# The shared expert as 16 token tiles among the routed experts

## Chip, cores and metric

One core of a Trainium2 chip runs the whole kernel. The metric is the device time of one execution in microseconds (us), a median of runs.

## What is computed

A transformer layer of 2048 tokens (2 sequences of 1024) and width 512: a modulated layer norm, causal attention with 16 heads, a second modulated layer norm that gives `h`, and a mixture of experts on `h`. Every token picks 6 of 64 routed experts of hidden width 352; each expert takes at most 128 tokens. A shared expert of hidden width 704 is applied to all tokens. Cut to the part that matters:

```
scores = softmax(h @ gate_w.T);  topk_w, topk_idx = top_k(scores, 6)
for each expert e, its first 128 tokens:  d = (silu(h @ w_gate[e]) * (h @ w_up[e])) @ w_down[e]
y = sum over the 6 picks of topk_w * d
y = y + (silu(h @ sh_gate.T) * (h @ sh_up.T)) @ sh_down.T
x = x + gb * y
```

## The kernel before

The program is a row of blocks; a block ends for all engines together. The first blocks (modulation, first norm, attention up to 610 us) are the same in both kernels. Two blocks concern the change.

**Routing block** (lines 966 to 1331, 614 to 958 us). It goes over four groups of 512 tokens, on every engine the same `step`. TensorE: output projection of the attention (L1036), transposes of it (L1075), transposes of `h2`, the second norm's result (L1086), logits (L1095), positions in the experts' lists (L1103 to L1108). VectorE: `normalize` (L1186), the choice of six experts and the place of each pick (L1253 to L1314). GpSimd: 24 indirect transfers for each group that scatter (token, weight) entries into `slot_dram` (L1016). Between these, TensorE does the shared expert of the group before: `gate_up` (L1051) in eleven chunks of twelve matmuls, 128 hidden units against 512 tokens, each value split in a rounded high part and a low rest (F32R) and three products of the parts, and `down` (L1062) in F32 against resident `sd`. VectorE adds the result to the rows `xs` (L1180, L1183), which SP stores to `out`. After the last group its shared expert runs alone, while the last scatters land and the slots are read back (L1005, L1330). Expert 0's weights are loaded into `first_w` meanwhile (L1002).

**Experts' block** (lines 1384 to 1577, from 963 us to the end). 64 steps, written as loops of four (`UNROLL`). Expert `e` has a list of 128 tokens. SP loads its weights, 2.1 MB in three transfers (L938, L939, L941), into one of four buffers, as soon as the product of the expert four before is done. GpSimd gathers its token rows from `h2_dram` (L961), four experts ahead, and later adds its weighted result to `out` by an indirect transfer that accumulates (L1408). Two experts can share a token, so an add waits for the landing of the add before it (L1406). TensorE's step: `half(e, 0)` (gate), transposes of the hidden values of `e - 1` (L1445), transposes of the rows of `e + 1` (L1425), `half(e, 1)` (up), `down(e - 1)` (L1458; F32R parts, nine matmuls). `half` (L1432) waits for all three transfers of its expert.

The engines' order is the program's; waits are on semaphores (`wait_ge`), written out by hand.

Of the kernel before, what the change touches and what calls it, by code (L numbers as in the profile page):

```python
# [22 lines left out]
P = 128  # L23
F32 = mybir.dt.float32
F32R = mybir.dt.float32r
BF16 = mybir.dt.bfloat16
U32 = mybir.dt.uint32
# [19 lines left out]
FS = 2 * F  # L47
SC = -(-FS // P)
SR = FS - (SC - 1) * P
# [35 lines left out]
def build(nc, x, wqkv, bqkv, wo, bo, gatew, wgu, wd, shgu, shd, c, wmod, out):  # L85
# [9 lines left out]
    with ExitStack() as ctx:  # L95
# [26 lines left out]
        tok_id = sb("tok_id", [P, GT])  # L122
# [60 lines left out]
        with nc.Block() as block:  # L183
# [33 lines left out]
            def _(pool):  # L217
                nc.gpsimd.iota(iota_e[:, :], [[1, E]], base=0, channel_multiplier=0,
                               allow_small_or_imprecise_dtypes=True).then_inc(const_g, 1)
                nc.gpsimd.iota(tok_id[:, :], [[P, GT]], base=0, channel_multiplier=1,  # L220
# [579 lines left out]


        NW = KD * 2 * F
        WORDS = NW + FC * D
        GU_W = KD * (2 * SC - 1) * P
        HOT_W = GT * TOPK * E
        late_a = sb("late_a", [P, 4 * GN + 2 * HOT_W])
        late_b = sb("late_b", [P, 2 * KD * GN + KD * D])
        slot_tok = sb("slot_tok", [P, E], U32)
        get_idx = [sb(f"get_idx{u}", [P, 1], U32) for u in range(UNROLL)]
        carve = Arena(late_a, 4 * GN + 2 * HOT_W).carve  # L810
        hot = carve([P, GT, TOPK * E]).rearrange("p t (k e) -> p t k e", e=E)
        hot_pos = carve([P, GT, TOPK * E]).rearrange("p t (k e) -> p t k e", e=E)
        silu = carve([P, 2, GN])
        x_mod = carve([P, 2, D])
        after_routing = Arena(late_a, 2 * HOT_W)
        slots = after_routing.carve([P, E, 2])
        xe = [after_routing.carve([P, D]) for _ in range(UNROLL)]
        carve = Arena(late_b, 2 * KD * GN + KD * D).carve
        oT = carve([P, 2 * KD, GN])
        woT = carve([P, KD, D])  # L820
        first_w = late_b[:, 0:WORDS]
# [3 lines left out]
        xs = sb("xs", [P, NT, D], scope=scope)  # L825
        sgu_parts = [sb(n, [P, KD * (2 * SC - 1), P], F32R, scope) for n in ("sgu_hi", "sgu_lo")]
        h2T_parts = [sb(n, [P, KD, GN], F32R, scope) for n in ("h2T_hi", "h2T_lo")]
        words3 = 11 * 1024
        carve = Arena(sb("arena3", [P, words3], scope=scope), words3).carve
        gw = carve([P, KD, E])  # L830
        sd = carve([P, SC, D])
        yT = carve([P, KD, GN])
        h2 = yT.rearrange("p k (t x) -> p (k t x)", x=P).rearrange("p (t d) -> p t d", d=D)
        h2T = carve([P, KD, GN])
        guS = carve([P, SC, GN])

        sgu_raw = [late_a[:, 0:GU_W // 2], guS.rearrange("p f t -> p (f t)")[:, 0:GU_W // 2]]
# [7 lines left out]
        lsub = carve([P, GT, E])  # L845
        lexp = carve([P, GT, E])
        lsum = carve([P, GT])
        lrec = carve([P, GT])
        top = sb("top", [P, GT, 8], scope=scope)
# [12 lines left out]
        PAIR = 2  # L862
        OUT_ORDER = (2, 3, 0, 1)
# [3 lines left out]
        get_ready = sem("get_ready")  # L867
        xe_in = [sem(f"xe_in{u}") for u in range(UNROLL)]
        xt_mm = sem("xt_mm")
        w_in = [sem(f"w_in{u}") for u in range(UNROLL)]  # L870
# [3 lines left out]
        oT_in = sem("oT_in")  # L874
        sgu_in = [sem("sgu_in0"), sem("sgu_in1")]
        sgu_hi = sem("sgu_hi")
        sgu_lo = sem("sgu_lo")
        h2_hi = sem("h2_hi")
        h2_lo = sem("h2_lo")
        x3_in = [sem("x3_in_first"), sem("x3_in_rest")]  # L880
# [3 lines left out]
        y_act = sem("y_act")  # L884
        y_dve = sem("y_dve")
# [8 lines left out]
        h2t_act = sem("h2t_act")  # L894
        h2t_dve = sem("h2t_dve")
# [7 lines left out]
        gu_mm = sem("gu_mm")  # L903
        gu_silu = sem("gu_silu")
        gu_done = sem("gu_done")
        sd_mm = sem("sd_mm")
        sd_tmp = sem("sd_tmp")
        sd_done = sem("sd_done")

        def wait_for(eng, what, value):  # L910

            if not isinstance(value, int) or value > 0:
                eng.wait_ge(what, value)

        def groups(eng, step):


            step(0)
            with eng.Fori(1, NGRP) as it:
                step(it)  # L920

        def some_x(it, t):

            return xs[:, bass.ds(it * GT + t, 1), :].rearrange("p a d -> p (a d)")

        def mod_rows(r, it):
            return rowsB[:, r, bass.ds(it // HB, 1), :].rearrange("p a d -> p (a d)")

        first = lambda it: isinstance(it, int) and it == 0

        PRODUCTS = ((0, 0), (0, 1), (1, 0))
        sgu_flat = [w[:, :, :].rearrange("p a c -> p (a c)") for w in sgu_parts]

        def load_expert(sp, e, u, buf):

            gu_w, d_w = expert_weights(buf)
            rows = wgu[e] if isinstance(e, int) else wgu[bass.ds(e, 1)].rearrange("a p c -> p (a c)")
            sp.dma_start(gu_w, rows.rearrange("p (k f) -> p k f", k=KD)).then_inc(w_in[u], 16)  # L938
            sp.dma_start(d_w[:, 0:FC - 1, :],  # L939
                         wd[e, 0:(FC - 1) * P, :].rearrange("(k p) d -> p k d", p=P)).then_inc(w_in[u], 16)  # L940
            sp.dma_start(d_w[0:FR, FC - 1, :], wd[e, (FC - 1) * P:F, :]).then_inc(w_in[u], 16)  # L941

        def expert_weights(buf):
            return (buf[:, 0:NW].rearrange("p (k f) -> p k f", k=KD),
                    buf[:, NW:WORDS].rearrange("p (k d) -> p k d", k=FC))

        def exists(e):

            return not isinstance(e, int) or 0 <= e < E

        def gather(pool, e, i, u):

            if not exists(e):
                return
            if not isinstance(i, int) or i > 0:
                wait_alone(pool, xe_in[u], i * 16)
            nc.gpsimd.tensor_copy(get_idx[u][:, :], slot_tok[:, bass.ds(e, 1)]).then_inc(get_ready, 1)  # L957
            pool.wait_ge(get_ready, e + 1)  # L958
            if not isinstance(i, int) or i > 0:
                wait_alone(pool, xt_mm, e - UNROLL + 1)  # L960
            pool.indirect_dma_start(  # L961
                out=xe[u], out_offset=None, in_=h2_dram,
                in_offset=bass.IndirectOffsetOnAxis(ap=get_idx[u][:, 0:1], axis=0),
                bounds_check=TD - 1, oob_is_err=True).then_inc(xe_in[u], 16)

        with nc.Block() as block:
            @block.sync
            def _(sp):
                def load_oT(it):
                    sp.dma_start(oT[:, it % 2 * KD:(it % 2 + 1) * KD, :], oT_cols[:, :, it * GN:(it + 1) * GN])\  # L970
                        .then_inc(oT_in, 16)

                def store_rows(it):

                    sp.wait_ge(sd_done, START + it * GT + GT)
                    sp.dma_start(out_rows[:, it * GT:(it + 1) * GT, :], xs[:, it * GT:(it + 1) * GT, :])\
                        .then_inc(out_base, 16)

                sp.sem_inc(h2_out, DSTART)
                load_oT(0)  # L980
                sp.dma_start(woT, wo).then_inc(wo_in, 16)
# [10 lines left out]
                for it in range(NGRP):  # L992
# [6 lines left out]
                    if it:  # L999
                        store_rows(it - 1)  # L1000
# [625 lines left out]
```

## Time and profile before

| | |
|---|---|
| median of 3 runs (lowest to highest) | 1533.3 us (1532.06 to 1535.87) |
| span of the profiled execution | 1532.7 us |
| busy: PE, DVE, ACT, POOL | 1373.7, 838.4, 584.9, 392.9 us |
| DMA moved | 248.96 MB |
| mean granted clock of TensorE | 0.967 |

The profiled execution's own time was not recorded apart from its span; the median is 0.6 us above it. PE is TensorE, PEld its weight loads, DVE VectorE, ACT ScalarE, POOL GpSimd, SP the engine that issues plain transfers; a "q" behind a name is that engine's sequencer. A row of the timeline reads: start in us, length in us, engine, line, operation, output <- inputs, count, and in brackets the idle time ahead of it and what ended that. One F32 matmul leaves two records. A group row ends with busy us, mean ns of one, and the idle time ahead of them. The windows give for each stretch its bounds and length, then busy us of PE, PEld, DVE, ACT and POOL with the number of instructions.

### The profile page before, as it was taken

The page shows a single profiled execution, that of the slowest core. Times are in us where ns is not written, and L with a number is a line of the kernel's source. Part 1 is how long each engine was busy: PE and PEld are TensorE (multiplying, and loading weights), DVE is VectorE, ACT ScalarE, POOL GpSimd, SP SyncE. Part 2 cuts the span into 40 slices and gives each one's busy share as a digit, 9 for nine tenths or more (in the row PEclk, how much of TensorE's full clock was granted, in tenths as well). Part 3 has the DMA queues.
Part 4 walks back from the last instruction along what each step waited for, and adds up shares of the span by engine and source line. Part 5 has one row for each costly group of instructions (what it writes and reads, how often), then busy time and mean ns, then how long its engine had stood idle before and what let it go on. Part 6 is the DMA issues. An engine that isn't in the chain of part 4 may idle for free. (4 is left out here: it accounts for less than half of the span.)

```text
span 1532.7 us, 25547 instructions
## 1 busy us (share of the span) xinstructions
PE 1373.7 (90%) x8388; PEld 894.0 (58%) x8388; DVE 838.4 (55%) x1628; ACT 584.9 (38%) x1229; POOL 392.9 (26%) x428
## 2 busy tenths in 40 slices
PE   5779989998999998569999999899889998989985
PEld 3346555665656566248474754566666666666653
DVE  4337555564656577454645552455555555555544
ACT  2246556564656666222121300333333333333321
POOL 0110101001010100014142425144443444344432
PEclk9989999999999999769999999899999999999998
DMA  7443414041432400810100021899999999999983
GB/s 302 100 107 78 101 41 111 36 111 44 104 77 62 112 16 15 308 56 29 55 28 28 28 85 29 318 333 308 312 310 306 324 299 322 296 328 307 321 276 71
DMA packets 79743, 248.96 MB, mean 162 GB/s; under 512 B 13600, under 2 KB 13984, under 8 KB 70304
## 3 DMA queue, kind: packets, MB, share of 16 engines
q1 hardware_dynamic: 61776, 212.77, 42.6%
q0 software_dynamic: 17872, 34.96, 10.3%
q8 instruction: 55, 0.90, 0.3%
q14 instruction: 40, 0.33, 0.1%
HBM read 182.79 MB, written 29.79 MB: 139 GB/s over the span
## 5 line engine op out<-in xcount | busy, mean ns | idle before, releaser
L753 DVE TENSOR_REDUCE arena<-psum 128x1 f32<-128x128 f32 (+7 forms) x256 | 192.1, 754 | 150.8 <-PE psum L641 148.3
L1432 PE MATMUL psum<-arena 128*128 128x352 f32 x768 | 244.7, 461 | 0.0
L714 ACT ACTIVATE arena<-psum,arena 128x128 f32<-128x128 f32 (+7 forms) x256 | 189.8, 742 | 115.0 <-DVE arena L753 111.4
L624 PE MATMUL psum<-hT,wg 128*128 128x512 f32 x384 | 186.9, 615 | 9.6 <-PEq L183 7.7
L1432 PEld LDWEIGHTS psum<-arena 128*128 128x128 f32 x768 | 142.7, 191 | 66.3 <-issue 1.3
L1016 POOL DMA_INDIRECT slot_dram<-entry,dest_u x96 | 96.6, 1006 | 319.2 <-DVE tok_id L1314 291.2
L1408 POOL DMA_INDIRECT out<-arena,add_idx x64 | 104.8, 1638 | 277.1 <-DMA out<-arena,add_idx 229.2
L651 PE MATMUL psum<-ident,arena 128*128 128x128 f32 x1152 | 173.2, 276 | 2.4 <-ACT arena L531 1.9
L639 PE MATMUL psum<-ks,qs 128*128 128x512 f32 (+3 forms) x384 | 151.3, 453 | 16.5 <-issue 6.8
L1504 ACT ACTIVATE arena<-psum 128x352 f32<-128x352 f32 x64 | 29.6, 463 | 308.9 <-PE psum L1432 308.9
L1528 DVE TENSOR_TENSOR guT_lo<-psum,guT_hi 128x256 fp32r<-128x256 f32 (+1 forms) x128 | 39.6, 351 | 189.8 <-ACT guT_hi L1497 189.8
L531 ACT COPY arena<-psum 128x512 f32<-128x512 f32 (+2 forms) x192 | 101.7, 530 | 82.2 <-PE psum L651 81.3
L651 PEld LDWEIGHTS psum<-ident,arena 128*128 128x128 f32 x1152 | 123.4, 141 | 9.3 <-issue 3.1
L539 POOL CAST arena<-arena 128x512 fp32r<-128x512 f32 x28 | 17.1, 610 | 391.1 <-ACT arena L505 322.9
L624 PEld LDWEIGHTS psum<-hT,wg 128*128 128x128 f32 x384 | 68.5, 196 | 66.3 <-issue 62.5
L639 PEld LDWEIGHTS psum<-ks,qs 128*128 128x128 f32 x384 | 64.5, 192 | 62.2 <-issue 46.4
L531 DVE COPY arena<-psum 128x128 f32<-128x128 f32 (+3 forms) x192 | 92.5, 482 | 12.2 <-PE psum L651 12.2
L664 PE MATMUL psum<-arena 128*32 128x128 f32 x2304 | 94.4, 279 | 3.7 <-DVE arena L763 3.0
L1458 PE MATMUL psum<-wd_hi,guT_hi 128*128 128x512 f32 (+1 forms) x192 | 93.0, 485 | 1.3 <-DVE guT_lo L1528 1.3
L1425 PE MATMUL psum<-ident,late_a 128*128 128x128 f32 x256 | 42.4, 289 | 53.2 <-DMA late_a<-h_dram,get_idx 46.3
L1062 PE MATMUL psum<-arena 128*128 128x512 f32 x192 | 88.8, 608 | 1.4 <-DVE arena L1174 1.4
L1539 DVE SCALAR_TENSOR_TENSOR arena<-psum,arena,rowsB 128x512 f32<-128x512 f32 x128 | 89.4, 738 | 0.4 <-PE psum L1458 0.4
(164 smaller groups left out, 2237.8 us busy)
## 6 DMA issues: line engine op xcount, KB each, us to landing
arena<-wgu SPq DMA_DIRECT2D x48, 1408.0 KB, 7.0
arena<-wd SPq DMA_DIRECT2D x48, 512.0 KB, 7.6
late_b<-wgu SPq DMA_DIRECT2D x16, 1408.0 KB, 7.1
qs<-arena SPq DMA_DIRECT2D x124, 128.0 KB, 2.4
ks<-arena SPq DMA_DIRECT2D x124, 128.0 KB, 2.4
arena<-wd SPq DMA_DIRECT2D x48, 192.0 KB, 9.5
late_b<-wd SPq DMA_DIRECT2D x16, 512.0 KB, 7.6
arena<-wmod SPq DMA_DIRECT2D x6, 1024.0 KB, 12.8
```

The lines of the kernel that those rows point to most:

```text
L531: ins = nc.scalar.copy(dst, src) if mine == 0 else nc.vector.tensor_copy(dst, src)
L624: last = nc.tensor.matmul(psum[:, p_bank(r, p), :], wg[:, k * 3 + part, :], hT[:, k, b * S + n * GN:b * S + (n + 1) * GN], start=(k == 0), ...
L639: nc.tensor.matmul(s[:, a:e], qs[b][:, h, i * P:(i + 1) * P], ks[b][:, h, a:e], start=True, stop=(e < w))
L651: last = nc.tensor.transpose(psum[:, BANKS[m % 2], (j - j0) * P:(j - j0 + 1) * P], prob[:, n % 4, j * P:(j + 1) * P], ident[:, :])
L664: last = nc.tensor.matmul(psum[h * HD:(h + 1) * HD, O_BANK, 0:P], v[b][:, j, h * HD:(h + 1) * HD], pT[:, i % 2, h, j * P:(j + 1) * P], sta ...
L714: nc.scalar.activation(prob[:, n % 4, 0:w], s_bank(n)[:, 0:w], ACT.Exp, bias=low[:, i % 2, h:h + 1], scale=-1.0, accum_out=den[:, i % 2, h ...
L753: nc.vector.tensor_reduce(low[:, i % 2, h:h + 1], s_bank(n)[:, 0:(i + 1) * P], AX_X, ALU.min)\
L1016: pool.indirect_dma_start(out=slot_dram, out_offset=bass.IndirectOffsetOnAxis(ap=dest_u[:, t, k:k + 1], axis=0), in_=entry[:, t, k, :], in ...
L1408: pool.indirect_dma_start(out=out, out_offset=bass.IndirectOffsetOnAxis(ap=add_idx[u][:, 0:1], axis=0), in_=dsc[u], in_offset=None, comput ...
L1432: last = nc.tensor.matmul(psum[:, 2 + up, 0:F], xeT[u % 2][:, k, :], wgu_s[u][:, k, up * F:(up + 1) * F], start=(k == 0), stop=(k == KD - 1))
L1458: last = nc.tensor.matmul(psum[:, 4 + u % 2, :], guT_parts[u % 2][x][0:w, k, :], wd_parts[u % 2][y][0:w, k, :], start=(k == 0 and (x, y) = ...
L1539: i_ = nc.vector.scalar_tensor_tensor(out=part_sum[b], in0=psum[:, 4 + u % 2, :], scalar=w_row[:, b, bass.ds(e, 1)], in1=rowsB[:, 2, b, :] ...
```

## The change

The shared expert leaves the routing block. In the experts' block there are now 80 items (`NI`): 16 runs of one shared item (128 tokens) and four routed experts. A shared item is two units (`HALVES`), each half of the shared expert (352 hidden units), shaped as a routed expert; all its products are of F32R parts, and the parts of its weights stay in SBUF (`sh_parts`). A shared item gathers its 128 rows and adds its result to `out` as a routed one does. The loops are written out. There are three weight buffers in place of four (`WB`). The rows `x` plus attention are stored to `out` in the routing block as they come.

```diff
+        WB = 3
+        XB = 4
+        AB = 4
+        NI = E + NT
+        RUN = NI // NT
+        def item(m):
+            return ("shared", m // RUN) if m % RUN == 0 else ("routed", m - m // RUN - 1)
...
```

The routing block, SP and GpSimd:

```diff
+                load_weights(sp, wbuf[0], shgu[0], shd[0], sh_in)
                 for it in range(NGRP):
...
+                    sp.wait_ge(x1_done, it * GT + GT)
+                    sp.dma_start(out_rows[:, it * GT:(it + 1) * GT, :], xs[:, it % 2 * GT:(it % 2 + 1) * GT, :])\
+                        .then_inc(out_base, 16)
...
+                    if it + 1 < HALVES:
+                        sp.wait_ge(sh_lo, len(PIECES_OF_W) * (it + 1))
+                        load_weights(sp, wbuf[0], shgu[it + 1], shd[it + 1], sh_in)
+                    elif it + 1 == HALVES:
+                        sp.wait_ge(sh_lo, len(PIECES_OF_W) * HALVES)
+                        load_weights(sp, wbuf[0], wgu[0], wd[0], w_in[0])
...
+                split_shared(0)
+                scatter(0)
+                split_shared(1)
+                for it in range(1, NGRP):
+                    scatter(it)
...
+                gather(pool, 0)
+                pool.wait_ge(tok_ready, 2)
+                for m in range(1, XB):
+                    gather(pool, m)
```

TensorE, ScalarE and VectorE there (`pick` is the choice of experts, `place` the rest of the routing; `round_shared` rounds a half's weights):

```diff
+                output_projection(0)
+                turn_y(0)
+                for it in range(NGRP):
+                    output_projection(it + 1)
+                    turn_h(it)
+                    logits(it)
+                    turn_y(it + 1)
+                    positions(it)
...
+                for it in range(NGRP):
+                    if it < HALVES:
+                        round_shared(it)
                     act.wait_ge(l2_var, it + 1)
                     nc.scalar.activation(std3, var3, ACT.Sqrt).then_inc(l2_std, 1)
...
+                def pick(it):
...
+                    if it:
+                        dve.wait_ge(scattered, 16 + it * GT * TOPK * 16)
                     for t in range(GT):
                         i_ = nc.vector.max(top[:, t, :], lexp[:, t, :])
...
-                    wait_alone(dve, scattered, DSTART + it * GT * TOPK * 16)
...
+                normalize(0)
+                for it in range(NGRP):
+                    pick(it)
+                    normalize(it + 1)
+                    place(it)
```

The experts' block (`n` counts units, `m` items):

```diff
+                for e in range(1, E):
+                    if e >= WB:
+                        sp.wait_ge(d_mm, last_unit[routed_item[e - WB]] + 1)
+                    load_weights(sp, wbuf[e % WB], wgu[e], wd[e], w_in[e % WB])
...
+                for m in range(NI):
+                    gather(pool, m + XB)
+                    wait_alone(pool, d_out, m + 1)
+                    if m:
+                        wait_alone(pool, added, m * 16)
                     pool.indirect_dma_start(
+                        out=out, out_offset=bass.IndirectOffsetOnAxis(ap=slot_tok[:, column(m):column(m) + 1], axis=0),
+                        in_=dsc[m % AB], in_offset=None, compute_op=ALU.add,
...
+                        for x, w in PRODUCTS:
+                            last = nc.tensor.matmul(psum[:, 2 + up, 0:F], xeT_parts[x][:, k, :],
+                                                    gu_of(sh_parts[q][w])[:, k, cols],
...
+                for n, (m, q) in enumerate(units):
+                    kind, e = item(m)
+                    if kind == "routed":
+                        pe.wait_ge(w_in[e % WB], (e // WB + 1) * 48)
...
+                    half(n, 0)
+                    turn_hidden(n - 1)
+                    turn_rows(next_item(n))
+                    wait_for(pe, gu_out, n)
+                    half(n, 1)
+                    down(n - 1)
...
+                    if m >= AB:
+                        dve.wait_ge(added, (m - AB + 1) * 16)
```

`down` of a shared item collects both units in one bank. The row indices are taken from `slot_tok` directly, so the two small copies ahead of each gather and add (L957, L1402) are gone.

## Rows read from the trace of the kernel before

**Rows 1.** Windows: engine busy us (instructions), clock, DMA share, GB/s.

```profile
775.00:850.00 75.00, 73.53 (x292) 46.66 (x291) 41.03 (x89) 14.03 (x20) 24.28 (x25) 1.00 0.08 28
1000.00:1500.00 500.00, 453.48 (x1843) 314.69 (x1842) 281.18 (x462) 167.68 (x344) 216.50 (x232) 0.99 0.97 310
```

**Rows 2.** Waits, 1000 to 1500 us (total, times, longest); two pieces of the chain.

```profile
PE psum L1425 <- DMA late_a<-h_dram,get_idx: 46.3, 47, 5.0
POOL out L1408 <- DMA out<-arena,add_idx: 216.1, 55, 5.4
...
1101.50 7.73 DMA out<-arena,add_idx
1110.09 8.03 DMA out<-arena,add_idx
```

**Rows 3.** Timeline of PE, one routed expert's step without a wait.

```profile
980.29 2.53 PE L1432 MATMUL psum<-arena 128*128 128x352 f32 x8
982.66 0.49 PE L1445 MATMUL psum<-ident,arena 128*128 128x128 f32 x3
983.42 2.53 PE L1432 MATMUL psum<-arena 128*128 128x352 f32 x8
987.88 2.53 PE L1432 MATMUL psum<-arena 128*128 128x352 f32 x8
```

**Rows 4.** Page, costliest groups: weight loads of the routed gate and up.

```profile
L1432 PEld LDWEIGHTS psum<-arena 128*128 128x128 f32 x768 | 142.7, 191 | 66.3 <-issue 1.3
```

**Rows 5.** Issue of the third transfer; L941 to landing, min/median/max.

```profile
981.72 0.34 SPq L941 DMA_DIRECT2D late_b<-wd  x1
...
DMA to landing us min/median/max: 7.6/9.4/17.7
```

**Rows 6.** DMA issues: KB each, us to landing, of a lone load.

```profile
wg<-wqkv SPq DMA_DIRECT2D x4, 768.0 KB, 4.3
```

**Rows 7.** Timeline of DVE and POOL at the last group's scatter.

```profile
907.16 0.17 DVE L1314 TENSOR_SCALAR tok_id<-tok_id 128x4 f32<-128x4 f32 x1
...
937.69 0.98 POOL L1016 DMA_INDIRECT slot_dram<-entry,dest_u  x1 [0.30 <-issue]
...
941.61 0.20 DVE L1330 CAST slot_tok<-late_a 128x64 uint32<-128x64 f32 x1 [7.36 <-DMA late_a<-slot_dram]
```

**Rows 8.** Timeline of DVE: first group, then routing of a later group.

```profile
639.73 0.69 DVE L1191 TENSOR_TENSOR xs<-xs,psum 128x512 f32<-128x512 f32 x1 [0.81 <-PE psum L1075]
651.67 0.75 DVE L1207 SCALAR_TENSOR_TENSOR arena<-late_a,arena,rowsB 128x512 f32<-128x512 f32 x1
681.79 0.17 DVE L1314 TENSOR_SCALAR tok_id<-tok_id 128x4 f32<-128x4 f32 x1
...
805.21 0.61 DVE L1264 MAX8 top<-arena 128x8 f32<-128x64 f32 x4
812.95 0.23 DVE L1284 TENSOR_TENSOR carry<-carry,gsum 128x64 f32<-128x64 f32 x1
825.91 0.19 DVE L1292 CAST carry_bf<-carry 128x64 bf16<-128x64 f32 x1
832.11 0.17 DVE L1314 TENSOR_SCALAR tok_id<-tok_id 128x4 f32<-128x4 f32 x1
```

**Rows 9.** POOL by line, and the switch of blocks ahead of the experts.

```profile
L961 POOL DMA_INDIRECT late_a<-h_dram,get_idx x64 | 71.8, 1122 | 57.5 <-POOL get_idx L957 54.9 <-PE psum L1425 2.6
L541 POOL TENSOR_TENSOR arena<-arena 128x512 f32<-128x512 f32 x28 | 35.6, 1272 | 4.1 <-POOL arena L539 0.2
...
963.26 1.09 PE L1425 MATMUL psum<-ident,late_a 128*128 128x128 f32 x4 [6.73 <-PEq L966]
965.11 4.97 PE L1432 MATMUL psum<-late_b,arena 128*128 128x352 f32 x8 [0.77 <-ACT arena L1488]
```

**Rows 10.** Timeline at the end: last expert's turn on PE, last add on POOL.

```profile
1513.01 0.49 PE L1445 MATMUL psum<-ident,arena 128*128 128x128 f32 x3
...
1524.72 1.57 POOL L1408 DMA_INDIRECT out<-arena,add_idx  x1 [3.77 <-DMA out<-arena,add_idx]
```

More of the change, by code:

```diff
@@ new lines, in build, with column, shared_before @@
+        units, first_unit, last_unit = [], [], []
+        for m in range(NI):
+            first_unit.append(len(units))
+            units += [(m, q) for q in range(HALVES if item(m)[0] == "shared" else 1)]
+            last_unit.append(len(units) - 1)
+        NU4 = len(units)
+        routed_item = [m for m in range(NI) if item(m)[0] == "routed"]
+        def column(m):
+            kind, n = item(m)
+            return E + n if kind == "shared" else n
+        def shared_before(m):
+            return sum(item(i)[0] == "shared" for i in range(m))
@@ L814, in build @@
[L814 to L821, printed above, removed]
-        scope = ExitStack()
-        xs = sb("xs", [P, NT, D], scope=scope)
-        sgu_parts = [sb(n, [P, KD * (2 * SC - 1), P], F32R, scope) for n in ("sgu_hi", "sgu_lo")]
@@ L902, in build @@
         dest_ready = sem("dest_ready")
[L903 to L908, printed above, removed]
         def wait_for(eng, what, value):
-            if not isinstance(value, int) or value > 0:
+            if value > 0:
                 eng.wait_ge(what, value)
[L915 to L941, printed above, removed]
@@ L1057, in down @@
-                def down(it):
-                    pe.wait_ge(gu_done, PAIR + it * SC + SC)
-                    for t in range(GT):
-                        for f in range(SC):
-                            rows = P if f < SC - 1 else SR
-                            last = nc.tensor.matmul(psum[:, 4 + t, :], guS[0:rows, f, t * P:(t + 1) * P],
-                                                    sd[0:rows, f, :], start=(f == 0), stop=(f == SC - 1))
-                        last.then_inc(sd_mm, 1)
@@ L1112, in _ @@
                 pe.wait_ge(wo_in, 16)
-                groups(pe, step)
-                for f in range(SC):
-                    gate_up(NGRP - 1, f)
-                down(NGRP - 1)
+                pe.wait_ge(bg_ready, 1)
+                output_projection(0)
[6 more added lines that the diff above has]
+                    positions(it)
@@ L1150, in step @@
                     act.wait_ge(r_sub, it + 1)
[L1151 to L1160 removed]
+                    nc.scalar.activation(lexp[:, :, :], lsub, ACT.Exp).then_inc(r_exp, 1)
@@ L1446, in turn_hidden, with down @@
                                                    ident[:, :])
                     last.then_inc(gt_mm, 1)
-                def down(e, u):
-                    if not exists(e):
+                def down(n):
+                    if n < 0:
                         return
-                    pe.wait_ge(gt_out, e + 1)
-                    wait_for(pe, d_read, e - 1)
-                    pe.wait_ge(wd_lo, e + 1)
+                    m, q = units[n]
+                    kind, e = item(m)
+                    pe.wait_ge(gt_out, n + 1)
+                    if kind == "routed":
+                        pe.wait_ge(wd_lo, e + 1)
+                        parts = [w[:, :, :] for w in wd_parts[e % 2]]
+                    else:
+                        parts = [wd_of(w) for w in sh_parts[q]]
+                    if q == 0 and last_in_bank(m) is not None:
+                        pe.wait_ge(d_read, last_in_bank(m) + 1)
+                    final = HALVES - 1 if kind == "shared" else 0
```

675 lines of the change are left out of this document (297 added, 378 removed).

## The prediction

> **What bounds the kernel now.** I read the windows first, then the waits, then the timelines of PE, DVE and POOL at the edges of the two blocks.
>
> In the routing block PE is busy 73.5 of 75 us, one group's period, at a full clock, while the DMA engines stand nearly still [rows 1]. It is bound by PE. In the experts' block PE is busy 453 of 500 us and the DMA engines 0.97 of the time at 310 GB/s [rows 1]. The idle time of PE is one wait: for the gathered rows of the next expert, 46.3 us in 47 cases. Behind it stands POOL, which waits 55 times for the landing of an add [rows 2]. The adds follow each other every 8.6 us (1101.50 to 1110.09), and the gather behind each starts that much later. A step without this wait takes PE 7.59 us (980.29 to 987.88) [rows 3]. So the adds' chain paces the experts there, about 1 us slower than PE would be, while it shares the DMA engines with 2.1 MB of weights a step.
>
> **The routing block after the change.** PE loses the shared expert there; what then sets the pace must be found in the code. `pick` of a group now waits for the scatters of the group before. DVE writes the last of a group at 907.16 + 0.17, POOL's 24 scatters end at 938.67, and the slots read back reach DVE at 941.61 [rows 7]. So from the end of `place` to landed scatters it is between 31.3 and 34.3 us less the slots' own load; I take 32. Behind that wait DVE does, one after the other: the rest of `pick` with the two small sums, 805.21 to 813.18, 8.0 us; `normalize` of the next group, 639.73 to 652.42, 12.7 us; the rest of `place`, 825.91 to 832.28, 6.4 us [rows 8]. None of it lies beside the scatters. The period is 32 + 27 = 59 us, against 75 now [rows 1], and not the 27 that DVE needs. PE's transposes, projections and logits of the next group fit beside the 32 us.
>
> The first group ends at 682.0 now [rows 8]. `normalize(1)` comes into its path, +12.7. PE projects group 1 ahead of group 0's transposes, and the square root of group 1 stands behind the rounding of the second weight half: 0 to 4 us, I take 1. That gives 696. Two periods: 814. The last group has no `normalize` behind it: 814 + 32 + 8.0 + 6.4 = 860. To the slots, 34.3 [rows 7]: 894.5. Three gathers on POOL, 1.1 us each with a gap [rows 9], 4 us: 898.5. Between the blocks PE now stands 6.7 us ahead of 963.26 [rows 9], its part in the switch; I take 5.5 (3 to 6.7): the experts start at 904, 59 us earlier than now. My bounds are 890 and 920, from the terms with a range above. SP's new loads and stores lie beside the scatters. GpSimd's splitting of a weight half, 4352 columns at 1.27 us for 512 [rows 9], takes 10.8 us; the second half's stands between the scatters of groups 0 and 1, where POOL waits 27 us for DVE anyway. Were it longer than that, the excess would be added once.
>
> **The experts' block: the shared items.** One step's parts on PE: a gate half of eight records 2.37 us; seven transposes 0.76, so 0.33 for the hidden values and 0.43 for the rows; up half and `down` together 4.46, so `down` 2.09 for nine matmuls of 512 columns, 0.232 each [rows 3]. A unit of a shared item has 24 matmuls of 352 columns in F32R, a form that the trace doesn't show. By columns from `down` they take 0.160 us. If the weight load of each were on the path, 0.191 [rows 4]. I take 0.162, since `down` has a load for each of its matmuls as well and hides it. A unit is 24 x 0.162 + 2.09 + 0.33 = 6.3 us, an item 2 x 6.3 + 0.43 = 13.05 us (12.95 to 14.4). A run of one shared and four routed items is 13.05 + 4 x 7.59 = 43.4 us, sixteen runs 694.6 us (at most +22).
>
> With 80 adds in some 700 us each has 8.7 us, as much as it takes now with more weights beside it. The lag that four routed items build up, 4 x 1 us, is given back in the shared item. So I count no wait for adds or gathers, and name that as a rival.
>
> **The experts' block: three weight buffers.** With four, a load is issued two steps before its expert, with three one step. The load of `e` waits for `down(e - 3)`, which ends with step `e - 2`. Three of the four experts of a run have the shared item's 13 us in between. The fourth has one step: 7.59 us. Against this stands: the step ends at 987.88 - 7.59 = 980.29, the third transfer is issued at 981.72 and lands 7.6 us later at the least, 9.4 in the median [rows 3, 5]. So the load takes 9.0 to 10.8 us, and PE, which waits for all three parts ahead of `half(n, 0)`, stands 1.4 to 3.2 us in each run. Nothing hides that: on PE the transposes and `down` of the expert before are queued behind this wait, DVE's `weigh` waits for those, and POOL's add for DVE. I take 1.9, nearer to the shortest, because now each load starts on the tail of the one before it, and this one would not. Sixteen runs: 30 us (22 to 51; 0 if it lands in time).
>
> The Trainium skill, "DMA: Bandwidth & Descriptors", section "Anatomy of one DMA — SWDGE (gpsimd) path", gives a transfer 2.0 us and its bytes at 436 GB/s, some 7.0 us for 2.16 MB as an estimate, measured there on the other path of issue. By that the load would land within the step and the sum would be 30 us less, the first rival below. The trace is slower: it has no load of an expert under 7.6 us for the last part alone [rows 5].
>
> **The sum.** Experts start at 904. The rows' transposes and copy take 1.85 us to the first half (963.26 to 965.11), the low part on DVE some 0.7 more, and the first half is slow, 4.97 instead of 2.5 us after PE stood still [rows 9]: 909. Then 694.6 + 30 gives 1634. Behind the last step it is now 1513.01 to 1532.7, 19.7 us, with two adds in a queue [rows 10]; without the queue I count 16 (14 to 20): 1650 span, and with the 0.6 us by which the median stands above the profiled span 1651 us. That is 118 us slower (7.7%). In short: 59 us gained in routing and some 45 of PE's waits, against 16 x 13.05 = 209 us of shared items that PE now does in a block where it has no room, 30 us of late weights, and a few us at the edges. The shared expert was not late before; it filled PE's time beside a routing that now runs into its own scatters.
>
> **Rivals.**
>
> *The load lands in time.* Speaks for it: alone, 768 KB take 4.3 us [rows 6]; with the other 1344 KB at the 310 GB/s of rows 1 that is 8.7 us, not far over the step. Against: rows 5. Time: 1651 - 30 = 1621.
>
> *The adds go on pacing the routed experts.* The 8.6 us may be an add's own length under a load of weights, and the buffers may not carry the lag over. Then a run is 4 x 8.6 + 13.05 = 47.45 us, sixteen 759, and the late weights vanish in the same wait: 909 + 759 + 16 + 1 = 1685. For it: 55 of the waits of POOL are for adds, and DVE now waits for the landed add itself, with all of its queue behind (the products for PE's transposes among them). Against: a shared item has only one add in 13 us.
>
> *Shared items ride free (faster).* PE's records are modelled; were adds the only bound of the experts' block, 80 of them would set its length. An add has a fifth less weights beside it, and might fall from 8.6 to 7.0 us: 904 + 30 to the first add + 79 x 7.0 + 10 = 1497. It decides from 7.45 us an add: below that the kernel is faster than before. Against it: PE's own work, 694.6 us by rows 3, would have to fit into 590; each shared item would have to take 6.5 us for 66 matmuls that cost 13.
>
> *The routing is slower than 920,* through the splitting on GpSimd, or code of the written-out loops that arrives late: above 1670, to 1720.
>
> **How the numbers follow.** My forecast, PE-paced with late weights, 1651: 0.45. Load in time, 1621: 0.20. Adds go on pacing, 1685: 0.24. Routing slower: 0.07. Shared items free: 0.03, and 0.01 that several terms fall together near no change. The range takes the first three with their bounds: 1621 less 14 for the earliest start and a short end gives 1605; 1685 with 14.4 us an item gives 1705. What a measurement of this kernel can tell from no change is about 0.3%, 5 us; only the free shared items and that last one do not lie far above it: slower 0.96, same 0.01, faster 0.03.
>
> **What would show it.** Routing: POOL's scatters of one group start some 59 us behind those of the group before, and DVE idles ahead of the MAX8 until they land. Weights: PE waits for a weight transfer ahead of one expert in four, 1.4 to 3.2 us, and hardly for gathers. Shared items: 13 us of PE each. DMA rate below 300 GB/s in the experts' block. It is wrong if PE still waits at the row transposes (then the adds pace), if no wait for weights shows, or if the experts start outside 890 to 920.

## The result, and the profile after

| | before | after |
|---|---|---|
| median | 1532.7 us (1531.3 to 1535.9, 4 runs) | 1702.25 us (1696.52 to 1706.99, 4 runs) |
| ratio | | 1.1085, 95% interval 1.1032 to 1.1138 |
| span of the profiled execution | 1532.7 us | 1705.3 us |
| mean granted clock of TensorE | 0.967 | 0.906 |
| experts' block starts (PE's first transposes) | 963.26 us | 911.86 us |
| from there to the end | 569.4 us | 793.4 us |

The change gains 51 us in the routing block and loses 224 us in the experts' block. The direction and the order of size are those of the forecast; the time is 51 us above its likeliest value and inside its range.

The windows of the kernel after (bounds, length, busy us of PE, PEld, DVE, ACT, POOL, granted clock, DMA share, GB/s), to be read against [rows 1]:

```profile
700.00:820.00 120.00, 47.30 (x198) 33.91 (x197) 58.48 (x130) 13.59 (x20) 53.19 (x48) 0.59 0.16 54
860.00:911.00 51.00, 0.00 (x0) 0.00 (x0) 3.81 (x13) 0.00 (x0) 27.74 (x28) 0.50 0.09 22
943.58:1668.20 724.62, 678.41 (x3062) 521.34 (x3061) 339.95 (x600) 204.35 (x465) 219.22 (x150) 0.96 0.75 234
```

PE was busy 73.5 of 75 us in the routing block before; now it is busy 47 of 120 us, stands for 51 us ahead of the experts, and no other engine is full there either. In the experts' block the DMA engines fall from 0.97 at 310 GB/s to 0.75 at 234 GB/s, and PE is busy 94% of the time. Its waits in that block (total, times, longest), and the longest waits of POOL from 943 to 1668 us, against [rows 2]:

```profile
PE psum L1343 <- DMA wbuf<-wd: 48.3, 16, 4.3
PE psum L1348 <- DVE xeT_lo L1461: 1.5, 1, 1.5
PE psum L1383 <- DVE guT_lo L1472: 1.3, 1, 1.3
...
POOL out L1316 <- DMA out<-arena,slot_tok: 182.8, 29, 8.5
POOL out L1316 <- DVE arena L1499: 175.6, 23, 11.1
```

PE's 46.3 us for gathered rows are gone. In their place stands one wait in each of the sixteen runs, for the last piece of an expert's weights. POOL now waits for DVE about as long as for its own adds, so the adds no longer pace.

One run on PE's timeline, from its second routed expert, against [rows 3]; then the granted clock (the 1.00, 0.50, 1.00 ahead of the DMA share) of three stretches, before the stand, the gate half behind it, and the up half with `down`; then the same for a run with a short stand:

```profile
980.18 2.53 PE L1343 MATMUL psum<-wbuf,arena 128*128 128x352 f32 x8
987.77 2.53 PE L1343 MATMUL psum<-wbuf,arena 128*128 128x352 f32 x8
995.12 0.40 PE L1383 MATMUL psum<-wd_hi,guT_lo 96*128 96x512 f32 x1
999.69 5.03 PE L1343 MATMUL psum<-wbuf,arena 128*128 128x352 f32 x8 [4.17 <-DMA wbuf<-wd]
1004.55 0.50 PE L1362 MATMUL psum<-ident,arena 128*128 128x128 f32 x3
1009.77 0.33 PE L1348 MATMUL psum<-sh_hi,xeT_hi 128*128 128x352 f32 x1
```

```profile
980.18:995.50 15.32, 15.32 (x65) 10.71 (x63) 8.11 (x15) 5.67 (x12) 6.02 (x5) 1.00 0.68 188
999.69:1004.55 4.86, 4.86 (x9) 2.76 (x9) 0.00 (x0) 0.00 (x0) 0.00 (x0) 0.50 1.00 315
1005.32:1009.77 4.45, 4.45 (x20) 3.22 (x18) 4.06 (x8) 2.27 (x5) 0.50 (x1) 1.00 0.03 12
...
951.80:954.27 2.47, 2.46 (x8) 1.58 (x9) 0.00 (x0) 0.00 (x0) 1.06 (x1) 1.00 1.03 360
```

The second expert's step is the 7.59 us of [rows 3] (980.18 to 987.77). The third lasts 11.92 us to 999.69, for PE stands 4.17 us. The fourth lasts 10.08 us to 1009.77, though nothing is waited for in it: its gate half takes 4.86 us where 2.37 is usual, at a granted clock of 0.50, the lower level of 1.2 GHz. Behind the stand of 1.58 us ahead of 951.80 the clock stays at 1.00 and the gate half takes 2.47 us. Over the sixteen runs the third steps are 50.9 us longer than 7.59 us each, and the fourth steps about 26.5 us (24.7 in the fifteen that another step follows, and 1.8 in the last one's gate half). Four runs have a stand of 1.3 to 1.6 us and a fourth step of 7.68 us; twelve have 2.1 to 4.3 us and 9.1 to 10.5 us.

The routing block on DVE's and POOL's timelines:

```profile
691.71 0.18 DVE L1223 CAST dest_u<-dest 128x24 uint32<-128x24 f32 x1
725.47 0.60 DVE L1182 MAX8 top<-lexp 128x8 f32<-128x64 f32 x4 [19.98 <-DMA slot_dram<-entry,dest_u]
727.16 6.83 DVE L1187 CAST arena<-top_i 128x32 f32<-128x32 uint32 x1
757.81 0.18 DVE L1223 CAST dest_u<-dest 128x24 uint32<-128x24 f32 x1
...
816.90 0.18 DVE L1223 CAST dest_u<-dest 128x24 uint32<-128x24 f32 x1
863.54 0.18 DVE L1223 CAST dest_u<-dest 128x24 uint32<-128x24 f32 x1
898.64 0.20 DVE L1243 CAST slot_tok<-slots 128x64 uint32<-128x64 f32 x1 [34.36 <-DMA slots<-slot_dram]
```

```profile
724.32 9.62 POOL L985 TENSOR_TENSOR sh_lo<-wbuf,sh_hi 128x2816 fp32r<-128x2816 f32 x3
```

The periods of the groups are 66.1, 59.1 and 46.6 us, and DVE idles ahead of each MAX8 (20 us here) until the scatters of the group before have landed. The copy at 727.16 takes 6.83 us in this group and 0.18 in the first one; GpSimd's splitting of the second weight half (724.32, 9.62 us) runs beside it.

### The profile page after: what moved, and what is told of

Read it like the earlier page. It is cut to its first block and busy times, and to the rows that moved or that the text cites. A ratio compares the mean times of both kernels' runs of the same rounds, so it can differ in the third digit from the quotient of the medians.

```text
span 1705.3 us, 25370 instructions
## 1 busy us (share of the span) xinstructions
PE 1401.8 (82%) x8884; PEld 981.4 (58%) x8884; DVE 834.5 (49%) x1663; ACT 599.0 (35%) x1315; POOL 407.9 (24%) x338
## 3 DMA queue, kind: packets, MB, share of 16 engines
q0 software_dynamic: 21456, 43.35, 11.7%
## 5 line engine op out<-in xcount | busy, mean ns | idle before, releaser
L1343 PE MATMUL psum<-wbuf,arena 128*128 128x352 f32 x1024 | 349.6, 487 | 48.3 <-DMA wbuf<-wd 48.3
L1343 PEld LDWEIGHTS psum<-wbuf,arena 128*128 128x128 f32 x1024 | 199.3, 201 | 150.8 <-DMA wbuf<-wd 55.3
L1316 POOL DMA_INDIRECT out<-arena,slot_tok x80 | 140.7, 1759 | 532.3 <-DMA out<-arena,slot_tok 198.7
L1438 ACT ACTIVATE arena<-psum 128x352 f32<-128x352 f32 x96 | 44.6, 465 | 551.3 <-PE psum L1343 397.8
L1472 DVE TENSOR_TENSOR guT_lo<-psum,guT_hi 128x256 fp32r<-128x256 f32 x192 | 59.3, 351 | 361.8 <-ACT guT_hi L1430 361.8
L1524 DVE TENSOR_TENSOR wd_lo<-wbuf,wd_hi 128x1024 fp32r<-128x1024 f32 (+1 forms) x128 | 116.6, 952 | 0.0
L933 POOL DMA_INDIRECT xe<-h_dram,slot_tok x80 | 93.7, 1171 | 36.7 <-issue 22.6
L1447 ACT CAST wd_hi<-wbuf 128x1024 fp32r<-128x1024 f32 (+1 forms) x128 | 101.3, 849 | 0.0
L1332 PE MATMUL psum<-ident,xe 128*128 128x128 f32 x320 | 48.8, 276 | 53.6 <-PEq L938 53.6
## 6 DMA issues: line engine op xcount, KB each, us to landing
wbuf<-wd SPq DMA_DIRECT2D x64, 192.0 KB, 10.2
```

Of the source, the lines that this page charges most:

```text
L1316: pool.indirect_dma_start(out=out, out_offset=bass.IndirectOffsetOnAxis(ap=slot_tok[:, column(m):column(m) + 1], axis=0), in_=dsc[m % AB], ...
L1343: last = nc.tensor.matmul(psum[:, 2 + up, 0:F], xeT[m % 2][:, k, :], gu_of(wbuf[e % WB])[:, k, cols], start=(k == 0), stop=(k == KD - 1))
L1447: i_ = nc.scalar.copy(wd_parts[e % 2][0][0:rows, ks, :], wd_of(wbuf[e % WB])[0:rows, ks, :])
L1524: i_ = nc.vector.tensor_tensor(wd_parts[e % 2][1][0:rows, ks, :], wd_of(wbuf[e % WB])[0:rows, ks, :], wd_parts[e % 2][0][0:rows, ks, :].bi ...
```

## The experiments

Theory, from this profile: three separate losses make the difference. (1) SP loads a weight buffer again only when the last product of the expert three before is done, which leaves the fourth expert of a run one step of lead. (2) Behind each stand PE works at half clock for a gate half. (3) Each group's choice of experts waits for the scatters of the group before. Rivals: three buffers are too few however early they are released; the slow step is a second shortage and not the clock; the adds take over as soon as the weights are in time; the routing block is bound by DVE's own work.

**e1_early: release a buffer when it has been read.**

```diff
-sp.wait_ge(d_mm, last_unit[routed_item[e - WB]] + 1)
+sp.wait_ge(u_mm, last_unit[routed_item[e - WB]] + 1)
+sp.wait_ge(wd_lo, e - WB + 1)
```

> The changed kernel, but SP issues the load of expert e when its buffer has been read (the up half of e - 3 and the splitting of its down weights are done), not when the whole product of e - 3 is done. Late weights (my theory): in the changed kernel PE stands 1.3 to 4.3 us in each run for the third transfer of the fourth expert, 48 us in all, and its next step is up to 2.9 us longer at a lower clock. Both go: a run falls from 48.4 to 43.5 us, the kernel from 1702 to about 1623. Rival, the adds pace the routed experts: PE then waits at the row transposes instead, a run stays at 47 us or more, and the kernel above 1680.

Measured: 1632.6 us (1630.9 to 1634.4), 1.061 times the time before (interval 1.046 to 1.076); the forecast was about 1623. A window of e1's experts' block:

```profile
943.00:1550.00 607.00, 607.00 (x2851) 475.63 (x2851) 315.59 (x560) 190.23 (x434) 200.38 (x140) 1.00 0.85 259
```

PE is busy 607.00 of 607 us at full clock; every routed step is 7.59 us. The profiled span is 76.2 us shorter than after's (1629.1), as much as third and fourth steps lost there together (50.9 + 26.5 = 77.4). So both losses hang on the late weights, the wait is one for the release and not for the number of buffers, and with weights in time the adds don't pace: 80 of them fit. By the medians the gain is 70 us; after's profiled execution was its longest.

**e2_before_late: the same short lead in the kernel before.**

```diff
-wait_for(sp, d_mm, e - UNROLL + 1)
+wait_for(sp, d_mm, e - UNROLL + 2)
```

> The kernel before with its four buffers, but each load is issued one step later, as three buffers would make it; nothing else. Late weights: every step then has one step's time for its load, which takes 9 to 11 us, so steps go from 8.6 to 10 to 10.8 us and the kernel to 1625 to 1675, with PE waiting for weights and no longer for gathers. Rival, adds pace and the load hides behind them: below 1560.

Measured: 1630.8 us (one run), 96 us more than the kernel before. PE's waits, and two starved steps:

```profile
PE psum L1432 <- DMA arena<-wd: 93.8, 33, 4.0
...
1211.02 4.30 PE L1432 MATMUL psum<-arena 128*128 128x352 f32 x8 [3.57 <-DMA arena<-wd]
1231.45 4.30 PE L1432 MATMUL psum<-arena 128*128 128x352 f32 x8 [3.33 <-DMA arena<-wd]
```

With no shared item about, a load that may start one step ahead of its expert is some 3.3 us late, and the eight records of the gate half behind take 4.3 us where they take 2.53 at full clock. From 1108 us on it is late in every second step only; that the longer step gives the next load its time is the likely reason, and no run tests it. From 1052 to 1099 us PE stands in every step, 1.4 to 1.7 us, and the gate half's records take 2.60 us.

**e4_fill: PE kept at work in the wait.** Fourteen matmuls whose results nobody uses stand ahead of the wait of each run's fourth expert.

```diff
 if kind == "routed":
+    if e % 4 == 3:
+        for _ in range(14):
+            nc.tensor.matmul(psum[:, 7, :], sh_parts[0][0][:, D:D + P], sh_parts[0][0][:, 0:D], start=True, stop=True)
     pe.wait_ge(w_in[e % WB], (e // WB + 1) * 48)
```

> The changed kernel with 14 matmuls of 512 columns into an unused bank put ahead of the wait for the fourth expert's weights, 3.2 us of work that computes nothing needed. If the slow step behind the stall comes from the clock, which falls while PE stands still, the stall is filled, the step behind it takes 7.6 us again in most runs and the kernel falls by some 20 us, to about 1680, though it does more. If the slow step has another cause (transfers that land, the weights themselves), the kernel takes 1702 or more.

Measured: 1685.9 us (one run), span 1684.2. The same run as above, on PE's timeline of e4:

```profile
1000.54 3.36 PE L1395 MATMUL psum<-sh_hi 128*128 128x512 f32 x14
1003.74 2.53 PE L1343 MATMUL psum<-wbuf,arena 128*128 128x352 f32 x8
1006.87 2.53 PE L1343 MATMUL psum<-wbuf,arena 128*128 128x352 f32 x8
1011.31 0.32 PE L1348 MATMUL psum<-sh_hi,xeT_hi 128*128 128x352 f32 x1
```

The fill costs 3.2 us a run, about what the stands did (3.0), and the fourth step is back at 7.57 us (1003.74 to 1011.31). The weights come at about the same time behind their issue (third transfer, minimum, median and maximum: 7.4, 10.0 and 13.2 us; in after 7.3, 10.2 and 13.3); in two runs PE stands 1.0 and 1.7 us more behind the fill, and the gate half takes 2.47 us. So the slow step is the clock that falls in or just behind the stand: 21 us of span came back for that alone, where 26.5 less 3 for the longer fill less 4 for a later start of the block make 19.5.

**e3_scatter: the wait for the scatters just ahead of what it protects.** `dest_u` and `entry` are what the scatters read; only their overwriting has to wait.

```diff
 def pick(it):
-    if it:
-        dve.wait_ge(scattered, 16 + it * GT * TOPK * 16)
 def place(it):
+    if it:
+        wait_alone(dve, scattered, 16 + it * GT * TOPK * 16)
     then(nc.vector.tensor_copy(dest_u[:, :, :], dest[:, :, :]))
```

> The changed kernel, but the wait for the last group's scatters stands where the kernel before had it, ahead of the write of the destinations, not ahead of the choice of the experts. My reading of the routing block: the period of a group is then no longer scatters plus VectorE's work (59 us) but the longer of the two chains, some 40 us; the slots arrive at about 840 instead of 899 and the kernel takes about 1645. Rival, PE's own chain (projection at the lower clock, transposes, logits) sets the period: over 50 us, and a gain below 30 us.

Measured: 1647.9 us (one run). DVE's and POOL's timelines of e3:

```profile
694.83 0.18 DVE L1223 CAST dest_u<-dest 128x24 uint32<-128x24 f32 x1
728.93 9.20 DVE L1203 TENSOR_TENSOR carry<-carry,gsum 128x64 f32<-128x64 f32 x1
743.48 0.18 DVE L1223 CAST dest_u<-dest 128x24 uint32<-128x24 f32 x1 [0.17 <-DVE dest L1220]
784.73 0.18 DVE L1223 CAST dest_u<-dest 128x24 uint32<-128x24 f32 x1 [0.17 <-DVE dest L1220]
818.72 0.18 DVE L1223 CAST dest_u<-dest 128x24 uint32<-128x24 f32 x1 [13.84 <-DMA slot_dram<-entry,dest_u]
853.90 0.19 DVE L1243 CAST slot_tok<-slots 128x64 uint32<-128x64 f32 x1 [34.43 <-DMA slots<-slot_dram]
```

```profile
728.40 8.43 POOL L985 TENSOR_TENSOR sh_lo<-wbuf,sh_hi 128x2816 fp32r<-128x2816 f32 x2
```

The slots come at 853.90, 44.7 us earlier; the undisturbed period is 41.2 us and not 59.1. So it was the place of the wait that set it. The other 14 us of span came in the experts' block, where the stands added up to 39.6 us in this run and not 48.3, and the steps behind them lost some 5 us less; why they were shorter I did not follow. The first period is 48.7 us: again the splitting holds up one small operation of DVE, another one, for 9.20 us in place of 0.23 (the row of POOL holds two of its three pieces; the third ends at 738.04).

Two of PE's stands in e3 show that the length of a stand alone does not settle whether the clock falls. Behind 3.19 us the gate half ran at 1.00, behind 1.82 us at 0.65:

```profile
1187.16 2.63 PE L1343 MATMUL psum<-wbuf,arena 128*128 128x352 f32 x8 [3.19 <-DMA wbuf<-wd]
1617.67 3.98 PE L1343 MATMUL psum<-wbuf,arena 128*128 128x352 f32 x8 [1.82 <-DMA wbuf<-wd]
```

**e5_split: the second splitting on DVE,** in the second group's `pick`, ahead of the wait.

```diff
 scatter(0)
-split_shared(1)
 ...
+if it == 1:
+    for n, (rows, cols) in enumerate(PIECES_OF_W):
+        dve.wait_ge(sh_hi, len(PIECES_OF_W) + n + 1)
+        nc.vector.tensor_tensor(sh_parts[1][1][0:rows, cols], wbuf[0][0:rows, cols],
+                                sh_parts[1][0][0:rows, cols].bitcast(F32), ALU.subtract).then_inc(sh_lo, 1)
```

> The changed kernel with one thing moved: the low part of the second shared half is made by VectorE, in the second group's choice of experts, and no longer by GpSimd behind the first group's scatters. Theory (a tensor operation on GpSimd holds VectorE's operations up while both run): the copy of the chosen experts' numbers in the second group takes 0.18 us again and not 6.83, the second group's scatters start about 59 us behind the first group's in place of 66.0, and the experts' block starts about 6.7 us earlier, less what the low part costs on VectorE where VectorE does not stand idle: it is put ahead of the wait of 18 to 20 us for the scatters, so that cost should be nothing. Time about 1696 us where the changed kernel has 1702. Rival (the second group was late for its scatters or for TensorE): the second period stays at 66 us and the time at 1702.

Measured: 1700.3 us (one run), the same as after. The copy takes 0.18 us again, and the period falls from 66.1 to 61.7 us (695.45 to 757.19), not to 59. POOL's and DVE's timelines of e5 show the rest:

```profile
695.45 0.18 DVE L1228 CAST dest_u<-dest 128x24 uint32<-128x24 f32 x1
708.99 4.82 DVE L1181 TENSOR_TENSOR sh_lo<-wbuf,sh_hi 128x2816 fp32r<-128x2816 f32 x3
757.19 0.18 DVE L1228 CAST dest_u<-dest 128x24 uint32<-128x24 f32 x1
```

```profile
708.87 0.98 POOL L993 DMA_INDIRECT slot_dram<-entry,dest_u  x1 [0.30 <-issue]
710.15 2.78 POOL L993 DMA_INDIRECT slot_dram<-entry,dest_u  x1 [0.30 <-issue]
713.23 1.43 POOL L993 DMA_INDIRECT slot_dram<-entry,dest_u  x1 [0.30 <-issue]
```

While DVE splits (4.82 us, half of GpSimd's time), two scatters take 2.78 and 1.43 us in place of 0.98: 2.25 us of the 6.7 go back that way. And the first group's end lies 3.7 us later than in after, by differences ahead of it that the edit doesn't touch; so a single time shows little here, and the period alone carries the verdict.

**e6_all: the three edits together.**

> Three edits at once: SP releases a weight buffer when it has been read instead of after the item's last product, the wait for the scatters stands ahead of the copy of the destinations, and the second half's low part is made by VectorE. If the three losses are separate, the sum of the single gains: 1702 less 70 (weights in time), less 45 to 54 (routing block), less 1 to 7 (low part on VectorE): 1571 to 1586 us, with no wait of TensorE for weights. Rival (an earlier start of the experts' block brings back a wait for the weights or the adds): above 1600 us with such a wait in the trace. In either case slower than the kernel before: the 43.4 us of a run of four experts and a shared tile, 16 times, and the 31.8 us that the block has left at both ends are 726 us, and the routing block would have to end by 805 us to reach 1533.

Measured: 1578.5 us (1577.6 to 1579.4), 1.027 (1.024 to 1.030). PE in e6's experts' block:

```profile
880.00:1540.00 660.00, 660.00 (x3096) 517.44 (x3096) 343.05 (x607) 206.46 (x472) 217.52 (x150) 1.00 0.84 259
```

The gains add up: PE has no wait and a full clock. What is left is its own work, and 48 us in which it stands from the last destinations (811.65) to its first transposes (859.90).

**e7_first: four shared tiles first,** on top of the three edits of e6. They need no routing; the block begins while GpSimd still scatters, and each group has destinations of its own (cut).

```diff
-    return ("shared", m // RUN) if m % RUN == 0 else ("routed", m - m // RUN - 1)
+KINDS = ["shared"] * 4 + (["routed"] * 5 + ["shared"]) * 12 + ["routed"] * 4
...
-dest_u = sb("dest_u", [P, GT, TOPK], U32, scope=scope)
+dest_u = sb("dest_u", [P, NGRP, GT, TOPK], U32)
```

> The three edits of the run before and a fourth: the first four shared tiles, which need no routing, stand at the head of the experts' block, and the block begins while GpSimd still scatters the last 32 of the 96 pieces (each group has destinations of its own, so no group waits for the scatters of the one before); the reading back of the slots and the gathers of the first experts run beside the four tiles, and then come twelve times five experts and a shared tile, and four experts. Theory (what the run before has left is TensorE's own work and some 50 us in which it stands between the last destinations and the first item): the destinations of the last group come at about 798 us where they came at 812, the block's first half starts about 9 us behind that, at 807 to 815, four tiles of 13.1 us end at 860 to 868, and the first expert starts there, where in the run before it started at 875.6 with one tile done: 39.3 us of work ahead and 8 to 16 us earlier, so 47 to 55 us less than 1578.5: 1523 to 1531 us, a little below the kernel before. Rival (the slots come later than the four tiles end, or five experts in a row wait for weights): TensorE waits for a gather at the first expert or for weights in the runs of five, and the time is 1540 us or more.

Measured: 1544.8 us (1540.7 to 1552.7, 10 runs), 1.0063 (1.0035 to 1.0091). The first half starts at 813.38, as the theory said, and no run of five waits for weights. The rows of the first four experts come in time. PE's waits in e7 from there:

```profile
PE psum L1344 <- DMA xe<-h_dram,slot_tok: 10.3, 11, 1.6
```

The four tiles' adds queue up behind the scatters on POOL, and the gathers of later experts stand behind those adds. So the mechanism of the kernel before is back for eleven experts, 10.3 us. The forecast, 1523 to 1531 us, was missed: the profiled run (1540.7 us) lies 10 us above it, as much as these waits, which the forecast did not have; the median lies 4 us higher still.

**e8_ahead: what e7 left over.** Both splittings on DVE ahead of its wait for the logits, and each gather two items further ahead of the adds; ScalarE rounds a half behind its square root, and the tiles' gathers stand among the scatters (cut).

```diff
-    if m >= XB:
-        gather(pool, m + XB)
+    if m >= 2:
+        gather(pool, m + XB + 2)
```

> The run before with what its trace showed as left over: both low parts of the shared halves are made by VectorE ahead of its wait for the router's products (it stood idle there 9.5 and 10.0 us, the low part takes 4.8 us), so that GpSimd runs no tensor operation beside VectorE; ScalarE rounds a shared half behind its square root; the gathers of the four tiles stand inside the second-to-last group's scatters and not behind them, with 12 of that group's 24 scatters ahead of the block's end; and each expert's gather is issued two items further ahead of the adds. Theory: the destinations of the last group come 4 us (first normalisation not slowed) and 5 us (second group's low part hidden) earlier, at about 791 us in place of 800, the block's first half at 797 to 804 in place of 813.4, and TensorE's 11 waits for gathers, 10.3 us, are gone: 1544.8 less 19 to 26 us, 1519 to 1526 us, below the kernel before by half a per cent to 1%. Rival (the first expert's rows now come late, since the shared tiles start earlier and the scatters of the last group do not): TensorE waits at the first expert for up to 10 us, and the time is 1529 to 1536 us, the same as before.

Measured: 1524.4 us (1519.2 to 1526.5, 8 runs), 0.9914 (0.9881 to 0.9947): faster than the kernel before by 0.5 to 1.2%. The first half starts at 804.69; of the waits for gathers one is left:

```profile
PE psum L1337 <- DMA xe<-h_dram,slot_tok: 4.7, 1, 4.7
```

**e9_before_gather: the kernel before with its gathers one expert earlier,** to see whether e8 owes its time to the change, and whether the adds did pace.

```diff
-gather(pool, e + UNROLL, i + 1, u)
+gather(pool, e + UNROLL + 1, i + 1 + (u + 1) // UNROLL, (u + 1) % UNROLL)
```

> The kernel before with each gather issued one expert earlier on GpSimd, ahead of the add that it stood behind; nothing else is changed. Theory (the chain of adds, 8.6 us each, paces the experts' block of the kernel before, and the gathers only pass that on to TensorE): TensorE's 46 us of waits for gathered rows go, but waits for the add reappear behind VectorE's weighing or at the end, where the last adds stand in a queue, and the time stays within 1525 to 1536 us. Rival (only the place of the gather in GpSimd's queue costs; the adds alone would keep up with TensorE's 7.59 us): the time falls by 30 to 46 us to 1488 to 1505 us, and the kernel before had a gain in it that owes nothing to the change.

Measured: 1525.5 us (1521.8 to 1538.5, 6 runs), 0.994 (0.989 to 0.999). Waits in e9's experts' block, and two adds of its chain:

```profile
POOL out L1408 <- DMA out<-arena,add_idx: 272.9, 60, 5.8
DVE arena L1556 <- POOL add_idx L1402: 113.6, 52, 4.2
...
PE psum L1433 <- DMA late_a<-h_dram,get_idx: 38.4, 46, 2.5
...
1446.81 7.62 DMA out<-arena,add_idx
1455.30 8.16 DMA out<-arena,add_idx
```

DVE now waits 52 times for the queue of adds, which follow each other every 8.5 us (1446.81 to 1455.30). So the adds pace the kernel before, as the theory had it, and the time does not fall to the rival's 1488 to 1505 us. One part of the forecast failed: PE's waits for rows were to go, and 38.4 of 46.3 us are left, so the gathers are only in part out of the adds' way. What that gives is some 10 us. e8 and e9 can't be told apart: the rearranged kernel beats the one before, but no run shows that this owes to the shared expert's new place.

## Why the prediction was right, and where it was off

Right, by its own steps:

- Routing: it put the group's period at 59 us and the last one at 46, from the wait for the scatters. They are 59.1 and 46.6, and DVE idles ahead of MAX8 as said.
- The shared item: 13.05 us forecast from `down`'s columns, 13.06 measured; its matmul 0.160 us. The dearer bound (weight loads on the path, 14.4) did not come.
- The rest of the step: 7.59 us, unchanged. The late load hits the fourth expert of each run, and that one alone.
- The adds stop pacing: no wait of PE for rows, DMA below 300 GB/s (234). That refutes the rival of 1685 us. The free shared items of 1497 us fell with the first point: PE does every column of them.
- What bounded the kernel before (the adds' chain): e9 bears it out, though PE's waits for rows stayed.

Off: the sum gave a span of 1650 us, the trace has 1705.3. The 55 us lie in four terms:

- *Start of the experts, 904 forecast, 911.86 measured: +7.9 us.* The prediction hid the second splitting on GpSimd in POOL's idle time and asked only whether it was shorter than that. It did not ask what runs on DVE meanwhile. It made one period 66.1 and not 59 us; with a first group 4 us earlier than forecast the slots came 4.1 us late. The switch of the blocks took 8.5 us from POOL's last gather (ended 903.35), not 5.5; what those 3 us are stays open: in e7, where the last gathers end at 804.99, PE starts 5.9 us behind them.
- *The stall, 1.9 us forecast, 3.0 measured: +21 us* (50.9 for 30). Its bounds were 1.4 to 3.2. Nine of the sixteen stands lie above them. The value near the short end was chosen because this load would not start on the tail of another. That reason failed: the load before had its third transfer issued at 966.88 and was long done, and yet the load at 987.96 (its third transfer at 988.87) was there at 999.65, 11.7 us, against the 9.0 to 10.8 of [rows 5]. The next load is issued at 995.55 and runs beside its last part; what made it long stays open. Landing of the third transfer, minimum, median and maximum, in after:

```profile
DMA to landing us min/median/max: 7.3/10.2/13.3
```

- *The clock behind a stall: not in the sum, +26.5 us.* The prediction had the row for it ([rows 9], a first half of 4.97 us after PE stood still) and used it once, at the block's start. The same thing happens behind twelve of the sixteen stalls. Each of the eleven that another step follows cost 1.5 to 3.0 us again in that step. e4 and the windows above show it.
- *The tail, 16 us forecast, 19.5 measured: +3.5 us.* The forecast left out the queue of adds at the end that [rows 10] show; it is there after as well, three adds in 12 us.

The four make 59 us; some 3 us came back, the first item's slow half among them (12.88 us with its start at half clock).

That 1702 lies inside the range is in part luck. The upper end, 1705, belongs to the rival whose adds go on pacing, with 14.4 us an item, and neither came (by its own terms it is 1706.6). With the shared item as it measured, the favoured path's own bounds (a start at 920, stalls of 51 us, an end of 20) reach 1651 + 16 + 21 + 4 = 1692. The clock behind the stalls, which the sum did not have, carried the time beyond that.

The rival of 1621 us, the load in time, was refuted: it was never in time, the shortest stand is 1.3 us. The Trainium skill, "DMA: Bandwidth & Descriptors", section "Anatomy of one DMA — SWDGE (gpsimd) path", would have had the 2.16 MB there in an estimated 7.0 us; the load above took 11.7 us.

## What to carry to other kernels

Price a stall twice: the wait itself, and the work behind it at the lower clock, where the clock falls; here the second was half as dear as the first. A buffer is free when its last reader is done, not when the item is: waits on its two readers in place of the one on the last product were worth 70 of 170 us, and a wait moved down to the copy that it protects another 45. Work taken off the engine that it filled and put where that engine is already the bound is paid in full, and what it leaves behind has to be worked out as a new chain, with the waits that the old work had covered.

## What the runs showed of the hardware that was not expected

- PE's granted clock falls in stands of a few us inside a busy loop, in an otherwise full block, or just behind them (in four of the twelve cases 0.1 to 0.5 us after PE was at work again): behind the twelve stands of 2.1 to 4.3 us the next gate half took 3.9 to 4.9 us where 2.37 is usual, at 0.50 in the stretch shown above; behind the four of 1.3 to 1.6 us it took 2.47 us, at 1.00. With 3.2 us of unneeded matmuls in the place of the stand it took 2.36 us. The length alone does not settle it, as the two stands of e3 show.
- A tensor operation of GpSimd and one of DVE can hold each other up: beside the splitting of 9.6 us single small operations of DVE took 6.83 us (0.18 alone) and 9.20 us (0.23 alone); beside DVE's splitting a scatter's issue took 2.78 us (0.98 alone). Not every operation is held: the four MAX8 at 725.47 took 0.60 us beside the splitting, as they do in [rows 8] (0.61). The Trainium skill, "SBUF — State Buffer", section "SBUF: two separate sides", says that the two share a pair of ports which one operation holds for its whole length; these rows agree that one waits for the other, but the copy was held to the end of three operations of GpSimd (6.12, 2.34 and 1.26 us), not of one.
